# Attention block and FFN on eight cores: order of the first loads, column norms, half-block latents, another bank plan, and the bias on VectorE

## The diff under test

Constants are loaded right after the first tile of x, and ScalarE waits for them only at tile 4; the loads of GpSimd's queue wait for x tiles. The sum of squares becomes a column (128 tokens x 1, four per block): ScalarE takes the root of 128x4, VectorE the reciprocal, puts it on a diagonal, and TensorE broadcasts it by a matmul with ones into bank 5. The first latent block is computed in two halves, as tiles come; LATU has two buffers; the first two Q jobs move ahead of `first_plan`. In the heads N, X and Y share bank 6 with Q, and K, V and O keep bank 7; some jobs move to other steps. The bias of the output projection is added to the residual by VectorE in quarters instead of GpSimd. In head 15 the projection's first 32 products are spread over all 12 steps.

```diff
 def head_plan(h):
-        side = {0: [("K", n, 0)], ..., 8: [("N", n)], 9: [("X", n)], 10: [("Y", n)]}
+        side = {0: [("K", n, 0)], ..., 7: [("N", n)], 8: [("X", n)], 9: [("Y", n)]}
-            for i, st in enumerate((5, 7, 9, 11)):          # V
+            for i, st in enumerate((6, 8, 10, 11)):
-        if h > 0 and s == 2:
+        if h > 0 and s == 4:
             put(s, ("O", h - 1, 1))
-            first = A_SPLIT[s] // 2
+            first = 0 if s == 3 else A_SPLIT[s] // 2
     if h == 15:
-        for k in range(28):
-            s = 7 + k // 6
-            put(s, ("P", 0, k // 16), k % 16, 1)
+        for s, d, lo, n in ([(s, 0, 2 * s, 2) for s in range(6)] + [(s, 1, 3 * s - 18, 3) for s in range(6, 10)]
+                            + [(10, 0, 12, 4), (11, 1, 12, 4)]):
+            put(s, ("P", 0, d), lo, n)
 def first_plan():
-    jobs = [("Q", 0, 0), ("Q", 0, 1), ("K", 0, 0), ...]     # banks 5 + i % 3
+    jobs = [("K", 0, 0), ("K", 0, 1), ("V", 0, 0), ...]     # banks 6 + i % 2 for 8 jobs, then 4 + i % 4
 # banks in the heads
-            order += [(job, 6 + job[2] % 2 if job[0] == "P" else 6 if job[0] == "Q" else 7)
+            order += [(job, 6 + job[2] % 2 if job[0] == "P" else 6 if job[0] in "QNXY" else 7)
 def sync_prog(e):
-        e.dma_start(out=CB ...)
         for n in range(4):
             e.dma_start(out=X[n] ...)
-        e.dma_start(out=CF ...); C2s; M2s
+            if n == 0:
+                CB; CF; C2s; M2s
+        e.wait_ge(v_latt, 16)
         e.dma_start(out=OUTB ...)
 def gpsimd_prog(e):
         for dl in range(4):
+            e.wait_ge(d_x[dl // 2], 16)
             e.dma_start(out=WKVA[dl] ...)
+            if h == 0: e.wait_ge(v_var, 3)       # before WQ
+            elif h == 1: e.wait_ge(v_xh, 14)
-            e.tensor_tensor(RES[t % 4], RES[t % 4], OUTB, Op.add)
 def vector_prog(e):
+        def diagonal(tb):
+            r = RSL[:, 4 * tb:4 * tb + 4]
+            e.wait_ge(s_rs, tb + 1)
+            chain(e.reciprocal(r, SDL[:, 4 * tb:4 * tb + 4]))
+            for i in range(4):
+                ins = e.tensor_scalar(DIAG[:, i * 128:(i + 1) * 128], IDF, RSL[:, 4 * tb + i:4 * tb + i + 1], None, Op.mult)
         def latent(tb):
-            e.wait_ge(s_rs, tb + 1)
-            chain(e.reciprocal(RS[:, :], RS[:, :]))
+            e.wait_ge(t_bc, tb + 1)
...
-                             LATU[:, dl * 512:(dl + 1) * 512], RS[:, :])
+                             LATU[tb % 2][:, dl * 512:(dl + 1) * 512], bank(5))
+        def residual(t, q):
+            if q == 0:
+                e.wait_ge(d_outb, 16)
+                e.wait_ge(d_r[t % 4], 16 * (t // 4 + 1))
+            r = RES[t % 4][:, q * 512:(q + 1) * 512]
+            ins = e.tensor_add(r, r, OUTB[:, q * 512:(q + 1) * 512])
...
+                if h == 15 and 2 <= s < 6:
+                    residual(0, s - 2)           # residual(t + 1, q) after each later token block
 def scalar_prog(e):
-        e.wait_ge(d_const, 48)
         sqrt_var(0)
+            if n == 4: e.wait_ge(d_const, 48)
 def tensor_prog(e):
         def sumsq(tb):
-                mm = e.matmul(bank(4), ONES, LSQ[:, dl * 512:(dl + 1) * 512], ...)
+            for i in range(4):
+                    mm = e.matmul(bank(4, i, i + 1), LSQ[:, dl * 512 + i * 128:...], ONES[:, 0:1], ...)
+        def broadcast(tb):
+            e.matmul(bank(5), ONEF[:, :], DIAG[:, :], start=True, stop=True)
+        for dl in range(4):
+            lat(0, dl, 0, 256)
+            if dl % 2 == 1: transposes(2 + dl // 2, ...)
+        for dl in range(4):
+            lat(0, dl, 256, 512)
+            transposes(4 + dl, ...)
+        work(("Q", 0, 0), 0, 16)                 # ("Q", 0, 1) after lat(3, 3)
```

More of the change, by code:

```diff
@@ L39, in head_plan @@
         n = h + 1
-        side = {0: [("K", n, 0)], 1: [("K", n, 1)], 2: [("K", n, 2)], 3: [("K", n, 3)], 8: [("N", n)],
-                9: [("X", n)], 10: [("Y", n)]}
+        side = {0: [("K", n, 0)], 1: [("K", n, 1)], 2: [("K", n, 2)], 3: [("K", n, 3)], 7: [("N", n)],
+                8: [("X", n)], 9: [("Y", n)]}
         if h < 12:
-            for i, st in enumerate((5, 7, 9, 11)):
+            for i, st in enumerate((6, 8, 10, 11)):
                 side.setdefault(st, []).append(("V", h // 4 + 1, 4 * (h % 4) + i))
@@ L53, in head_plan @@
             at = sum(A_SPLIT[3 * (s // 3):s])
-            first = A_SPLIT[s] // 2
-            put(s, ("Q", n, s // 3), at, first)
+            first = 0 if s == 3 else A_SPLIT[s] // 2
+            if first:
+                put(s, ("Q", n, s // 3), at, first)
             for job in side.get(s, []):
@@ L62, in head_plan @@
     if h == 15:
-        for k in range(28):
-            s = 7 + k // 6
-            put(s, ("P", 0, k // 16), k % 16, 1)
+        for s, d, lo, n in ([(s, 0, 2 * s, 2) for s in range(6)] + [(s, 1, 3 * s - 18, 3) for s in range(6, 10)]
+                            + [(10, 0, 12, 4), (11, 1, 12, 4)]):
+            put(s, ("P", 0, d), lo, n)
     return steps, ends
 def first_plan():
-    jobs = [("Q", 0, 0), ("Q", 0, 1), ("K", 0, 0), ("K", 0, 1), ("V", 0, 0), ("K", 0, 2), ("K", 0, 3), ("V", 0, 1),
-            ("N", 0), ("V", 0, 2), ("V", 0, 3), ("X", 0), ("V", 0, 4), ("V", 0, 5), ("Y", 0)]
-    return jobs + [("V", 0, tt) for tt in range(6, 16)]
+    jobs = [("K", 0, 0), ("K", 0, 1), ("V", 0, 0), ("K", 0, 2), ("V", 0, 1), ("V", 0, 2), ("V", 0, 3), ("K", 0, 3),
+            ("V", 0, 4), ("V", 0, 5), ("V", 0, 6), ("N", 0), ("V", 0, 7), ("V", 0, 8), ("X", 0), ("V", 0, 9),
+            ("V", 0, 10), ("Y", 0)]
+    jobs += [("V", 0, tt) for tt in range(11, 16)]
+    return [(job, 6 + i % 2 if i < 8 else 4 + i % 4) for i, job in enumerate(jobs)]
 UNITS = {"Q": 16, "K": 4, "V": 4, "N": 3, "X": 1, "Y": 1, "O": 4, "P": 16}
@@ L165, in build_nc @@
     WKVA = [at(f"WKVA{i}", 2048, BF16, o_wolo + 4096 * i) for i in range(4)]
-    LATU = at("LATU", 2048, F32, o_wolo + 16384)
+    LATU = [at("LATUa", 2048, F32, o_wolo + 16384), at("LATUb", 2048, F32, o_bc)]
     LSQ = at("LSQ", 2048, BF16, o_wolo + 24576)
-    RS = at("RS", 512, F32, o_wolo + 28672)
+    DIAG = at("DIAG", 512, F32, o_wolo + 28672)
     XH = [at(f"XH{i}", 2048, BF16, o_ksq + 4096 * i) for i in range(4)]
@@ L210, in build_nc @@
     ONEF = small("ONEF", 128)
+    SDL = small("SDL", 16)
+    RSL = small("RSL", 16)
     NBS = small("NBS", 2)
@@ L244, in build_nc @@
     v_c2 = sem("v_c2")
-    v_wqb = sem("v_wqb")
     v_var = sem("v_var")
     v_xh = sem("v_xh")
+    v_diag = sem("v_diag")
     v_latt = sem("v_latt")
@@ L270, in build_nc @@
     s_silu = sem("s_silu")
-    g_res = sem("g_res")
+    v_res = sem("v_res")
     t_rope = sem("t_rope")
@@ L275, in build_nc @@
     t_ss = sem("t_ss")
+    t_bc = sem("t_bc")
     t_q = sem("t_q")
@@ L292, in build_nc @@
     PLAN = [head_plan(h) for h in range(16)]
-    order = [(("T", n, half), 6 + half) for n in range(16) for half in range(2)]
-    order += [(job, 5 + i % 3) for i, job in enumerate(first_plan())]
+    order = []
+    for n in range(16):
+        order += [(("T", n, half), 6 + half) for half in range(2)]
+        if n in (7, 15):
+            order.append((("Q", 0, n // 8), 6))
+    order += first_plan()
     for h in range(16):
         for st in PLAN[h][0]:
-            order += [(job, 6 + job[2] % 2 if job[0] == "P" else 6 if job[0] == "Q" else 7)
+            order += [(job, 6 + job[2] % 2 if job[0] == "P" else 6 if job[0] in "QNXY" else 7)
                       for job, lo, _ in st if lo == 0]
@@ L341, in sync_prog @@
     def sync_prog(e):
-        e.dma_start(out=CB[:, :], in_=cb_d.ap()[:, :]).then_inc(d_idb, 16)
         for n in range(4):
             e.dma_start(out=X[n][:, :], in_=xq_d.ap()[n * 128:(n + 1) * 128, :]).then_inc(d_x[n], 16)
-        e.dma_start(out=CF[:, :], in_=cf_d.ap()[:, :]).then_inc(d_const, 16)
-        e.dma_start(out=C2s[0:64, :], in_=c2_d.ap()[:, :]).then_inc(d_const, 16)
-        e.dma_start(out=M2s[0:64, :], in_=m2_d.ap()[:, :]).then_inc(d_const, 16)
+            if n == 0:
+                e.dma_start(out=CB[:, :], in_=cb_d.ap()[:, :]).then_inc(d_idb, 16)
+                e.dma_start(out=CF[:, :], in_=cf_d.ap()[:, :]).then_inc(d_const, 16)
+                e.dma_start(out=C2s[0:64, :], in_=c2_d.ap()[:, :]).then_inc(d_const, 16)
+                e.dma_start(out=M2s[0:64, :], in_=m2_d.ap()[:, :]).then_inc(d_const, 16)
         for n in range(4, 16):
@@ L408, in gpsimd_prog @@
         for h in range(16):
-            if h >= 3:
+            if h == 0:
+                e.wait_ge(v_var, 3)
+            elif h == 1:
+                e.wait_ge(v_xh, 14)
+            elif h >= 3:
                 e.wait_ge(t_q, count(("Q", h - 3, 1)))
@@ L425, in gpsimd_prog @@
         load_wo(12, 16)
[L426 to L433, removed]
+        e.wait_ge(t_av, 192)
+        for i in range(4):
+            e.dma_start(out=W8[i][:, :], in_=gu_d.ap()[i, :, :]).then_inc(d_gu[i], 16)
         for io in range(4, 48):
@@ L476, in normalise @@
```

(139 more changed lines are left out.)

## What the kernel has to compute

```
x = x + attention(layernorm(x))          # x: 4 x 2048 x 2048, float32
x = x + ffn(layernorm(x))
attention: lat = rmsnorm(x @ wkv_a.T) * norm_w        # 512 wide
           k, v = split(lat @ wkv_b.T);  q = x @ wq.T + wq_b
           rope factors on the last 64 of 128 features of q and k
           16 heads, causal softmax(q k / sqrt(128)) v;  then @ out_w.T + out_b
ffn:       (silu(x @ gate * gs) * (x @ up * us)) @ down * ds   # fp8 weights, 6144 wide
```

## Where the time went without the edit

| | before |
|---|---|
| median of 3 runs, us | 1783.73 (1777.84 to 1787.31) |
| the profiled execution, us | 1775.28 |
| its span (slowest of 8 cores), us | 1773.8 |
| TensorE matmul busy, us | 1618.8 (91%) |
| VectorE / ScalarE / GpSimd busy, us | 486.0 / 367.3 / 105.2 |
| chain that ended last | PE 86%, DVE 6%, issue 3%, DMA 2%, ACT 2% |

### One profiled run, no edit

How to read it: one execution, slowest core, us unless ns; L and a number is a source line. 1 busy time by engine, 2 the same in 40 slices (tenths; PEclk the granted TensorE clock), 3 DMA queues, 4 the chain that set the end, 5 groups by cost and what they waited for, 6 DMA issues and landing times.

```text
span 1773.8 us, 23076 instructions; the slowest of 8 cores (1758.7 to 1773.8 us)
## 1 busy us (share of the span) xinstructions
PE 1618.8 (91%) x8914; PEld 781.4 (44%) x8914; DVE 486.0 (27%) x1013; ACT 367.3 (21%) x496; POOL 105.2 (6%) x140
## 2 busy tenths in 40 slices
PE   0768888888888979999999999999999999999999
PEld 0433444444444544444444444444444444444444
DVE  2773544444444455531111111111111111111111
ACT  0443344444444541111010100101010000000000
POOL 1000000000000022300000000000000000000000
PEclk9979999999999989999999999999999999999999
DMA  9620224211111249334436454464443254748310
GB/s 202 226 95 1 43 40 78 52 29 18 19 28 17 50 101 200 128 98 45 38 34 60 41 54 42 42 60 43 41 40 32 24 49 95 77 92 96 80 48 36
DMA packets 33097, 115.03 MB, mean 65 GB/s; under 512 B 3744, under 2 KB 6112, under 8 KB 28640
## 3 DMA queue, kind: packets, MB, share of 16 engines
q0 software_dynamic: 18432, 60.83, 30.9%
q1 hardware_dynamic: 14560, 52.73, 8.8%
HBM read 233.08 MB, written 16.78 MB: 141 GB/s over the span
## 4 chain that ended last, share of the span: by engine, by line
PE 86%; DVE 6%; issue 3%; DMA 2%; ACT 2%; DVEq 0%; SPq 0%; ACTq 0%
PE PS L949 19%; PE PS L929 19%; PE PS L935 19%; PE PS L780 6%; PE PS L911 5%; PE PS L799 4%; PE PS L789 3%; PE PS L757 3%; PE PS L841 3%; PE PS L862 2%; DMA M2s<-m 2%; PE PS L740 1%; ACT OT L677 1%; PE PS L822 1%; DMA X<-xq 1%
## 5 line engine op out<-in xcount | busy, mean ns | idle before, releaser
L929 PE MATMUL PS<-X2T,W 128*128 128x512 bf16 x1536 | 347.2, 379 | 1.1 <-DVE RES L583 1.1
L935 PE MATMUL PS<-X2T,W 128*128 128x512 bf16 x1536 | 347.2, 379 | 0.0
L621 DVE SCALAR_TENSOR_TENSOR FUSE<-PS,CF,SIL 128x512 bf16<-128x512 f32 x96 | 72.1, 751 | 589.8 <-PE PS L935 581.3
L929 PEld LDWEIGHTS PS<-X2T,W 128*128 128x128 fp8e4 x1536 | 150.2, 98 | 182.2 <-issue 1.5
L935 PEld LDWEIGHTS PS<-X2T,W 128*128 128x128 fp8e4 x1536 | 150.3, 98 | 181.3
L688 ACT ACTIVATE P<-PS,NEGB 128x1024 bf16<-128x1024 f32 x192 | 172.5, 903 | 196.0 <-PE PS L841 160.2
L725 ACT ACTIVATE SIL<-PS,CF 128x512 bf16<-128x512 f32 x96 | 66.1, 689 | 584.5 <-PE PS L929 584.5
L949 PE MATMUL PS<-WDa,FUSE 128*128 128x512 fp8e4 x768 | 166.1, 379 | 1.2 <-DVE FUSE L621 1.2
L949 PE MATMUL PS<-WDb,FUSE 128*128 128x512 fp8e4 x768 | 166.1, 379 | 0.0
L780 PE MATMUL PS<-XQT,WQ 128*128 128x512 bf16 x512 | 142.0, 389 | 4.5 <-DVE QBb L492 2.4
L949 PEld LDWEIGHTS PS<-WDa,FUSE 128*128 128x128 bf16 x768 | 75.0, 98 | 92.1 <-issue 1.6
(11 more groups left out here) (116 smaller groups left out, 1136.7 us busy)
## 6 DMA issues: line engine op xcount, KB each, us to landing
W<-gu POOLq DMA_DIRECT2D x48, 512.0 KB, 8.4
X<-xq SPq DMA_DIRECT2D x8, 1024.0 KB, 11.6
WQ<-wq POOLq DMA_DIRECT2D x16, 512.0 KB, 5.3
X<-xo SPq DMA_DIRECT2D x8, 1024.0 KB, 5.2
WO<-wo POOLq DMA_DIRECT2D x16, 512.0 KB, 8.9
RES<-xq SPq DMA_DIRECT2D x8, 1024.0 KB, 11.7
res_scr<-RES SPq DMA_DIRECT2D x8, 1024.0 KB, 5.7
RB<-res_scr SPq DMA_DIRECT2D x32, 256.0 KB, 4.2
```

Source lines behind the costliest of these rows:

```text
L621: e.scalar_tensor_tensor(FUSE[:, io * 1024 + qb * 512:io * 1024 + qb * 512 + 512], bank(2 * (f % 3) + 1), USC[:, io:io + 1], SIL[f % 3][:, ...
L929: mm = e.matmul(bank(2 * (f % 3)), W8[io % 4][:, c * 128:(c + 1) * 128], X2T[:, c * 1024 + qb * 512:c * 1024 + qb * 512 + 512], start=(c = ...
L935: mm = e.matmul(bank(2 * (f % 3) + 1), W8[io % 4][:, 2048 + c * 128:2048 + (c + 1) * 128], X2T[:, c * 1024 + qb * 512:c * 1024 + qb * 512 ...
```

## Timing with the edit

New time over old: 0.944, so faster.

The changed kernel took 1683.01 us against 1782.47 for the kernel before: a ratio of 0.944, 95% interval 0.9407 to 0.9472. The profiled executions, 1775.28 and 1683.09 us, differ by 92.2 us; that is what the traces can account for.

The account below looks back on a forecast made before the run. TensorE was taken as the bound, idle in three stretches the change reaches, with the FFN untouched. Gains of 20 + 14 (entry), 28 (heads) and 7 (last head) sum to 69 us, so 1715 us, range 1682 to 1748.

Parts of the forecast that it names:

- Heads: Twelve heads: separate banks remove 36.5 us of TensorE waits; some returns behind OT and as waits for exponentials, leaving 28 us.
- Entry: Kernel start: earlier constants give 20 us before loads set the pace; smaller reciprocal with queries in the gaps gives 14 us.
- Head 15 and the projection: Last head, 620 to 640 us: TensorE idles 7.6 us while VectorE awaits the biased residual; spread products, moved bias give 7 us.
- The other side: Whole kernel: entry gains nothing, VectorE waits for the last head's residual, heads' waits move to OT; 1800 us; slower 0.04.

## Afterwards

### Why the prediction was right in direction and too small

The main cause of the measured outcome: N, X and Y, the three small jobs that form the bound for the next head's exponential and wait for VectorE, no longer share a PSUM bank (one of the buffers that TensorE writes) with V and K. Undoing this one line of the bank plan on the changed kernel costs 50.3 us (1733.3 against 1683.0); doing it alone on the kernel before shortens heads 0 to 14 from 436.1 us to 392.5, or 399.4 on two cores. The prediction was 1715 us, 69 less than before; the medians moved by 99.5 us, the profiled executions by 92.2. The other 7 us lie between executions of the kernel before, which took 1775 to 1787 us; only the shortest has a trace, so they stay open, but in five later ones two of the eight cores took 1775 to 1786 us at a granted clock of 0.965 to 0.969, and the other six 1758 to 1770. The measured 1683.0 lies inside the stated range of 1682 to 1748 by 1 us: the direction and the main cause were right, and the range held only just.

- **Heads: forecast 28 us, measured 51.5. This is the step that failed: the size of the term.** The prediction counted only waits, 36.5 us of them, with some returning. That part was good: idle time fell by 25.2 us, and V's wait for O did grow (9.5 to 20.4 us), as it had said. It put the clock at nothing: a matmul can be slower behind such a wait. In one head of the kernel before, TensorE stood idle for 1.29 us while V, in the same bank as Y, waited for VectorE's eviction of Y, and then worked from about 253 to 257 us at a granted clock of down to 0.50, 1.2 of 2.4 GHz. Such falls came twelve times in heads 0 to 14. Without these waits the stretch's clock went from 0.95 to 1.00, and the busy time of the same matmuls from 376.8 to 350.5 us: another 26.3. The change of banks alone gave 21.8 of them, to 355.0 us; the last 4.5 came with the moved steps at the same clock. The hint was there beforehand: a V matmul (one that makes values of the next heads) took 431 ns on the mean, and one of the same shape in the FFN 379. With the bank undone it took 441 again, and the clock was 0.95.

  The Trainium skill describes such a case in "TensorE: Matmul & The Clock Gate", section "A second HAM failure mode: psum-queue depth-cycling": short idles between groups of matmuls while the kernel cycles through PSUM banks let the clock swing between half and full, with 379 ns as the median at full clock. The traces agree: the median of V's matmuls is 379 ns in the kernel before too, and it is the mean that rises to 431, and to 441 with the bank undone. What they add is that not every idle does it: in the changed kernel V waits for O twelve times, for 1.67 to 1.78 us, and the clock stays at 1.00.

- **Entry: forecast 34 us, measured 30.9.** The sum was near, in part by luck, since its parts were not right. The prediction gave the constants 20 us and said that the loads would then set the pace; they did, at 253 GB/s with the DMA engines fully busy from 20 to 40 us. But it gave the gain to the constants alone. Putting the constants back late costs 9.0 us, and letting GpSimd load its weights from the start costs 8.9, because tile 1 of x then arrives 10.7 us later. Each is worth about 9 us with the other in place; the two were not undone together. About half of a later start is made up behind it. The column norm gives about 7.5 us (the traced execution without it took 1690.5 us, and its heads began 5 to 10 us later), of the 14 that the prediction had given it together with the earlier queries. The queries and the half blocks were not run alone.

- **Head 15 and the projection: forecast 7 us, measured 9.9, by another mechanism.** The prediction said that VectorE waits in head 15 for the residual to which GpSimd adds the bias. It did not wait there: a mask, 0.29 us elsewhere, took 4.48 while GpSimd's addition of 4.49 us ran, and TensorE waited for it and for the output behind it; the clock of that stretch fell to 0.75. VectorE's one wait for the residual, 4.5 us, came later, in the projection. The 9.9 us compare the slowest cores; core by core the two stages gained 2.3 to 10.4, 6.1 on the mean. Moving only the bias back costs 4.3 us, and 2.1 of these 6.1 on the mean; how much the spread of the projection over the head gives by itself was not run.

- **The other side, 1800 us**, asked for x tiles every 11.3 us and for the waits of the heads to move to O. The second half began: V's wait for O doubled, by 10.9 us, while K's of 5.4 us went, against 36.5 us of other waits that went.

### What to carry to other kernels

Keep jobs that wait for another engine's answer (a small reduction here) out of the bank of the dense jobs that follow them: where each job waits for the one before it in its bank, the next job inherits that wait. Here they went to Q's bank, and Q's waits stayed small (6.1 us against 4.5 with nothing else changed). When a wait is taken out of a dense stretch whose granted clock is below 1.00, price it twice, the idle time and the slow matmuls after it; the mean duration of one matmul, set beside the same shape in an undisturbed stretch, shows the second part before anything is run. At the start of a kernel, small loads that gate an engine go first, and large ones that are needed later are held back: here each was worth about 9 us with the other in place.

### What was not expected of the hardware

A VectorE instruction can last until a GpSimd instruction beside it ends: masks of 128x256 in bf16, 0.28 us in the median, took up to 4.48 us on the slowest core of the kernel before and 4.17 with the bias put back on GpSimd, whose 128x2048 additions took about 4.5 us; with the bias on VectorE none of the 128 masks took over 0.294. The second layernorm's 128x2048 normalisation shows it too, 4.66 us at most before and 1.35 in all eight tiles after. The Trainium skill states, in "GPSIMD Engine Reference", section "8. Key points", that GpSimd shares its SBUF interfaces (those to the on-chip memory) with VectorE, with contention for instructions of two SBUF inputs or in a 2-port mode. The traces agree for the masks, which have two inputs: on five of the eight cores a stretched mask ends about 0.15 us after the addition beside it.

The clock's cost comes in equal pieces: on the slowest core of the kernel before it fell to 0.50 twelve times in heads 0 to 14, at idle times of 1.2 to 1.3 us, and the change of banks alone took 21.8 us off the busy time, about 1.8 us a fall.
